# Who turns the row numbers of a scatter into integers: one VectorE cast per batch, or GpSimd before each transfer

## The diff under test

The cast of a whole batch of row numbers from float to integer on VectorE is gone, and `r_placed` is now signalled by the last sum before it. GpSimd casts the column of 128 numbers that one indirect DMA needs itself, 64 small copies in all. The copy of transfer n + 1 stands before transfer n, except at the two places where a batch begins. A new semaphore `x_row` counts the copies, and each transfer waits for its own.

```diff
+            def row_number(n):
+
+                t, k = divmod(n, TOP_K)
+                for b, (low, high) in enumerate(BATCHES):
+                    if n == TOP_K * low:
+                        pool.wait_ge(sem("r_placed"), b + 1)
+                nc.gpsimd.tensor_copy(row_place[:, k, t:t + 1], pos[:, k, t:t + 1]).then_inc(sem("x_row"), 1)
+
             def send(t, k):
 
+                n = TOP_K * t + k
+                if n == 0:
+                    row_number(0)
+                if n + 1 < TOP_K * TILES and TOP_K * BATCHES[1][0] not in (n, n + 1):
+                    row_number(n + 1)
+                elif n == TOP_K * BATCHES[1][0]:
+                    row_number(n)
+                    row_number(n + 1)
+                pool.wait_ge(sem("x_row"), n + 1)
                 nc.gpsimd.indirect_dma_start(out=sorted_dram, out_offset=bass.IndirectOffsetOnAxis(ap=row_place[:, k, t:t + 1], axis=0),
                                              in_=xf_all[:, t, :], in_offset=None, bounds_check=UNUSED - 1,
                                              oob_is_err=False).then_inc(sem("x_sent"), 16)
@@
                 for b, (low, high) in enumerate(BATCHES):
                     if t == low:
-                        pool.wait_ge(sem("r_placed"), b + 1)
                         pool.wait_ge(sem("d_xfa"), high)
@@
                 for k in range(TOP_K):
                     mine = rt[1 + k][:, tiles, :]
                     then(nc.vector.tensor_tensor(mine, mine, place_of[:, tiles, :], ALU.mult))
-                    then(nc.vector.tensor_reduce(pos[:, k, tiles], mine, AX.X, ALU.add))
-                nc.vector.tensor_copy(row_place[:, :, tiles], pos[:, :, tiles]).then_inc(sem("r_placed"), 1)
+                    ins = nc.vector.tensor_reduce(pos[:, k, tiles], mine, AX.X, ALU.add)
+                    if k < TOP_K - 1:
+                        then(ins)
+                ins.then_inc(sem("r_placed"), 1)
                 then(nc.vector.tensor_tensor(next_row[b + 1][:], total, next_row[b][:], ALU.add))
```

## The program it belongs to

```python
x = x + _L0_ffn_ref(_L0_cond_ref(x, ...), W_fc, W_proj)
x = x + _L1_ffn_ref(_L1_cond_ref(x, ...), ...)

# inside _L1_ffn_ref, after its own small attention block:
xf = _rmsnorm(X, g2).reshape(-1, d)
rw = jax.nn.softmax(xf @ Wr.T + expert_bias, axis=-1)
topw, topi = jax.lax.top_k(rw, TOP_K)            # TOP_K = 2 of 8 experts
topw = jax.nn.softmax(topw, axis=-1)
combine = jnp.sum(one_hot(topi, 8) * topw[..., None], axis=1)
shared = _swiglu(xf, sW1, sW2, sW3)
h = silu(einsum('td,efd->etf', xf, eW1)) * einsum('td,efd->etf', xf, eW3)
eo = einsum('etf,edf->etd', h, eW2)
return X + shared + einsum('te,etd->td', combine, eo)
```

## The kernel as it stood

| what | value |
| --- | --- |
| median of 3 runs | 1438.91 us (1438.79 to 1440.34) |
| profiled execution, own time | 1436.87 us |
| span of the profile | 1434.5 us |
| TensorE (PE) busy over the span | 1294.6 us, 90% |
| VectorE (DVE), ScalarE (ACT), GpSimd (POOL) busy | 72%, 63%, 51% |
| indirect DMAs `sorted<-xf_all`, starts | 1103.6 to 1195.1 us |
| their durations, min / median / max | 971 / 973 / 1381 ns |
| casts `row_place<-pos` on DVE | 2, at 1102.4 and 1139.5 us, 183 and 177 ns |
| loads `rows<-sorted`, median from issue to landing | 2.1 us |
| PE busy in the stretch 1160 to 1198 us | 38.0 of 38.0 us |
| PE busy in the stretch 1198 to 1300 us | 101.63 of 102 us |

### Its profile

How to read it: one execution, slowest core, us unless ns; L and a number is a source line. 1 busy time by engine, 2 the same in 40 slices (tenths; PEclk the granted TensorE clock), 3 DMA queues, 4 the chain that set the end, 5 groups by cost and what they waited for, 6 DMA issues and landing times.

```text
span 1434.5 us, 43158 instructions
## 1 busy us (share of the span) xinstructions
PE 1294.6 (90%) x15310; PEld 1148.4 (80%) x15311; DVE 1036.2 (72%) x2136; ACT 899.7 (63%) x2312; POOL 729.1 (51%) x829
## 2 busy tenths in 40 slices
PE   4899999999689999889999999688997889999980
PEld 3799999998579999778888888567886778888870
DVE  4898888888736555787887887778887786555545
ACT  4767777777356666656666666468775654555545
POOL 2555565564435454545445444479874763333330
PEclk9999999999799999999999999899998999999995
DMA  8200000001030000000000000020001633333319
GB/s 231 54 11 8 8 11 8 9 9 38 3 87 1 1 0 1 3 9 10 8 9 9 8 9 11 24 57 15 14 14 49 227 122 100 106 101 100 102 42 351
DMA packets 87015, 71.06 MB, mean 50 GB/s; under 512 B 49981, under 2 KB 80831, under 8 KB 85824
## 3 DMA queue, kind: packets, MB, share of 16 engines
q1 hardware_dynamic: 80320, 51.73, 12.7%
q0 software_dynamic: 6528, 17.05, 3.3%
HBM read 39.47 MB, written 24.02 MB: 44 GB/s over the span
## 4 chain that ended last, share of the span: by engine, by line
PE 59%; issue 19%; POOL 11%; DVE 6%; ACT 3%; DMA 1%; DVEq 0%; ACTq 0%; POOLq 0%; SPq 0%
PE psQ L2341 9%; PE psW L2029 7%; PE psQ L1951 7%; PE psW L2320 5%; POOL pn L760 5%; PE psQ L2142 3%; POOL rq L786 3%; PE psS L2142 3%; PE psW L2130 3%; PE psM L2130 3%; PE psS L2053 2%; PE psT L1980 2%; PE psT L2064 2%; PE psM L2003 2%; PE psT L2309 2%
## 5 line engine op out<-in xcount | busy, mean ns | idle before, releaser
L1951 PE MATMUL psQ<-xT,wq 128*128 128x256 f32 x1536 | 221.6, 295 | 3.5 <-ACT cur L1117 1.8
L2029 PE MATMUL psW<-wout,oT 128*128 128x256 f32 x1536 | 205.1, 291 | 1.0 <-ACT oT L980 1.0
L1951 PEld LDWEIGHTS psQ<-xT,wq 128*128 128x128 f32 x1536 | 201.6, 198 | 4.4 <-issue 2.6
L2029 PEld LDWEIGHTS psW<-wout,oT 128*128 128x128 f32 x1536 | 194.0, 196 | 1.2 <-ACT oT L980 1.2
L2341 PE MATMUL psQ<-W,exT 128*128 (+1 forms) x624 | 172.4, 412 | 0.0
L760 POOL TENSOR_TENSOR pn<-ex,rden 128x1024 f32<-128x1024 f32 x64 | 124.5, 1945 | 43.5 <-DVE rden L1443 43.5
L980 ACT ACTIVATE oT<-psT,small 128x512 fp32r<-128x512 f32 x128 | 81.0, 684 | 91.7 <-PE psT L2064 91.6
L804 POOL TENSOR_TENSOR hT<-hf,hT 128x512 fp32r<-128x512 f32 x64 | 85.7, 1338 | 102.2 <-ACT hT L1113 102.0
L915 POOL DMA_INDIRECT results<-result,idx x72 | 69.9, 972 | 132.6 <-ACT result L1245 129.3
L772 POOL TENSOR_TENSOR masked_bias<-bias_t,negmask 128x1024 f32<-128x1024 f32 x32 | 68.7, 2148 | 132.6 <-DVE ex L1411 132.6
L1370 DVE SCALAR_TENSOR_TENSOR oT<-psT,small,oT 128x512 fp32r<-128x512 f32 x128 | 90.2, 747 | 54.6 <-ACT oT L980 54.6
(11 more groups left out here) (304 smaller groups left out, 3405.2 us busy)
## 6 DMA issues: line engine op xcount, KB each, us to landing
rows<-sorted SPq DMA_DIRECT2D x72, 132.0 KB, 2.1
both<-results SPq DMA_DIRECT2D x8, 1024.0 KB, 11.9
raw_w<-W SPq DMA_DIRECT2D x27, 256.0 KB, 4.8
vv<-vp SPq DMA_DIRECT2D x256, 16.0 KB, 1.8
out<-X SPq DMA_DIRECT2D x8, 512.0 KB, 9.4
X<-x SPq DMA_DIRECT2D x1, 3584.0 KB, 17.8
bvv<-v_all SPq DMA_DIRECT2D x128, 16.0 KB, 1.8
sorted<-rows SPq DMA_DIRECT2D x9, 132.0 KB, 1.8
```

Of the source, the lines that this page charges most:

```text
L1951: mm = nc.tensor.matmul(psQ[:, cc, h * QT:h * QT + QT], wq[w][:, k, c * P:c * P + P], xT[g % 2][u][:, k, :], start=(k == 0 and j == 0), st ...
L2029: mm = nc.tensor.matmul(psW[:, 0:D], oT[u][:, c, :], wout[w][:, c, :], start=(u == 0 and c == 0 and w == 0), stop=(u == 1 and c == CH - 1))
```

## A guess before measuring

TensorE was taken to bound the kernel, with GpSimd almost level. GpSimd's 4.3 us of growth less 1.3 of margin gave a 3.0 us stall: 1438.9 + 3.0 = 1441.9, say 1442 us, range 1438.7 to 1455.

## On the chip

New time over old: 1.0023, so close to no change.

| | before | changed |
| --- | --- | --- |
| median of 37 runs each | 1439.02 us | 1442.82 us |
| lowest and highest | 1434.53, 1442.93 us | 1439.49, 1445.88 us |
| profiled execution, own time | 1436.87 us | 1446.08 us |
| span of the profile | 1434.5 us | 1443.2 us |

The ratio is 1.0023, with a 95% interval of 1.0017 to 1.0029: the changed kernel is slower by about 3.3 us by the ratio (2.4 to 4.2), 3.8 us by the medians. The two profiled executions differ by more, 8.7 us. Most of that arose before anything that the diff touches: the clearing of a `rows` buffer began at 913.51 us before and at 918.42 us after.

What follows compares the result with a forecast made beforehand.

Steps and rivals of the forecast that it cites:

- The stretch behind the transfer at 1160 us has nothing to hide a copy in, and what comes before is swallowed: GpSimd, 1160.09 to 1195.11 us: no real waiting in 35.02 us; small growth of the first 36 transfers vanishes in earlier waits.
- the 9.6 us of waiting: GpSimd's waits for TensorE over all, mostly just before 1160 us, taken as room for the early copies.
- A period grows by 0.16 us, 27 periods give 4.3 us: GpSimd, transfer to transfer: copy 0.24 us plus start 0.02 less 0.10 of issue, over the 27 periods to 1195.11 us.
- The margin is 1.3 us: First load lands about 1200.5 us, TensorE's first routed tile starts about 1201.9; GpSimd's loss beyond this stalls TensorE one for one.
- the load's median landing of 2.1 us: First load, issued at 1198.44 us, was taken to land this much later, at about 1200.5 us.
- Taking two casts from VectorE gives nothing, since the loads hang on GpSimd: VectorE: two removed casts of 0.18 us may bring TensorE forward by some tenths, but not the loads.
- The copy costs about 0.1 us and vanishes in the issue gap: Rival on GpSimd: copy fits the 0.30 us of issue, time stays 1438.9 us; chance of within 0.2%: 0.42.
- a stall of 3.0 us: TensorE before its first routed tile: 4.3 us lost by GpSimd less 1.3 of margin, added to 1438.9 us.

## Review

### Why the prediction was right

- **The main cause.** The changed kernel is slower by 0.23% (0.17 to 0.29) because its 64 one-column copies, the last 24 above all, stand in GpSimd's queue among the 64 indirect DMAs. The first load of sorted rows waits for the last indirect DMA, and TensorE, full otherwise, waits for that load: 2.17 us before the first routed tile in the profile after, nothing in the profile before. With one cast per batch on GpSimd instead of the copies the time was that of before (ratio 1.0002, 0.9988 to 1.0015); with a second copy ahead of each it was 0.56% over it (0.36 to 0.76) and the stall 7.63 us.
- **"The stretch behind the transfer at 1160 us has nothing to hide a copy in, and what comes before is swallowed."** Right, and shown; but the 9.6 us of waiting that it was read from were 4.7 us in truth, since the view counts 14 ordinary gaps of 0.30 us among them. By the prediction's own 0.16 us, 36 transfers would have lost 5.8 us and not all have been swallowed. With copies for the first 40 transfers alone GpSimd's last transfer came 0.31 us later against TensorE's last shared tile (ratio 1.0010, 0.9997 to 1.0023); with copies for the last 24 alone 3.15 us later (ratio 1.0029, 1.0017 to 1.0041), as much as with all 64. With those same 24 copies made in one go ahead of the full stretch, right behind a wait for TensorE, the ratio was 0.9995 (0.9982 to 1.0008).
- **"A period grows by 0.16 us, 27 periods give 4.3 us."** Too large by far. The copy took 0.19 us when nothing disturbed it and the transfer behind it 0.16 of idle time, not 0.20, so the period from one transfer to the next went from 1.28 to 1.34 us. The 27 periods lost 2.56 us, and the 29 from transfer 34 on 3.17, of which only 1.74 are steady growth (26 periods). What I did not see in the diff was transfer 40 (of 64, counted from 0), the first of batch 2: there the copy isn't made one ahead, and the transfer waits 0.68 us behind it, so that this period grew from 1.42 to 1.97 us, 0.55 more. Two more periods, of 1.66 and 1.78 us, had transfers that themselves lasted 1.30 and 1.42 us, and add 0.38 and 0.50; why these were long is open. That 1442 us came so near is partly luck: 27 times the measured 0.06 us less the margin of 1.3 us would have given a stall of 0.3.
- **"The margin is 1.3 us."** That is the time from the landing of the first load to its use by TensorE, before. By what GpSimd lost and TensorE stalled in the profile after (3.17 and 2.17) it was 1.0. I took the load's median landing of 2.1 us; the changed kernel's first load was used 2.62 us after its issue. The margin isn't fixed either: over the profiled executions with a stall, the time from the start of the last transfer to the first routed tile was between 5.52 and 7.53 us.
- **"Taking two casts from VectorE gives nothing, since the loads hang on GpSimd."** Right as far as the runs can tell: with a cast of the same size put back on VectorE as idle work the ratio was 1.0020 (1.0007 to 1.0033), and the stall 2.42 us. A relief of about half a microsecond isn't excluded.
- **"The copy costs about 0.1 us and vanishes in the issue gap."** This was the way to no change. Part of it is true: the 0.30 us of issue between two transfers did shrink, to 0.16, and took in most of the copy. The rest, with the wait at transfer 40 and the two long transfers, was enough.

I predicted 1442 us, from a stall of 3.0 us; 1442.82 us were measured, 3.8 us over before by the medians. The stall in the trace is one execution's, and it is 1.6 us short of the medians' difference, though just 0.2 short of the interval's lower end (2.4 us). Two further kernels whose last transfer came as late against TensorE, one with copies for the last 24 transfers alone and one with idle work on VectorE, stalled 2.76 and 2.42 us in their profiles. Where the rest comes from is open. The spread of landing times is one candidate. The stretch before the transfers is another: the kernel with one cast per batch on GpSimd had no stall in its profile and a median 1.9 us over before, within its interval. The part behind the first routed tile was 0.80 us longer in the profile after (233.24 against 232.44 us), but it varied from 232.27 to 233.58 over the seven profiles with the clock at full speed there.

### What to carry to other kernels

Look for the engine that is level with the busiest one, not only for the busiest one: here GpSimd needed 1.28 us per transfer, 2.56 per tile, and TensorE 2.54 per tile, so a growth of 0.06 us per transfer, one exposed wait and two long transfers reached the end after a margin of one microsecond. A wait that a profile puts down to another engine is room only for what it exceeds the ordinary gap. Small operations that feed a queue of DMAs belong ahead of the full stretch and in one piece: one cast of 24 columns took 0.22 us on GpSimd where 24 casts of one column took 3.40. When work is made one step ahead, look at where the chain of steps begins anew (here at a batch's first transfer), since there its whole latency is paid.

### What the runs showed of the hardware

- A one-column copy from float to integer on GpSimd took 0.19 us between two indirect DMAs, and the indirect DMA behind it began 0.16 us after its end; two indirect DMAs in a row stood 0.30 us apart. When the transfer had to wait for a copy just made, the gap was 0.68 us behind two such copies and 0.81 behind one cast of 24 columns.
- A transfer that GpSimd had to wait for began 0.81 us after the end of what released it in three different cases: TensorE's transpose (ended at 1156.73 us, transfer 34 began at 1157.54, before), the cast on GpSimd (ended at 1171.02, transfer 40 began at 1171.83, with one cast per batch), and the transpose with a copy in between (ended at 1162.46, transfer 34 began at 1163.27, after). In the last case the copy cost nothing. The very first transfer took longer, 0.98 us behind its cast.
- From the start of the last indirect DMA on GpSimd to the first load that waited for it, it was 3.33 to 3.35 us in five of the eight profiled executions, and 4.12, 4.41 and 5.32 in the other three. By the chain that ended last in the profile after, the transfer landed 2.44 us after its start, and SyncE issued the load 0.89 us later. In the three late executions the landing took 3.23, 3.52 and 4.42 us, and SyncE's part was again 0.89. The Trainium skill, in DMA: Bandwidth & Descriptors, section "Anatomy of one DMA — SWDGE (gpsimd) path", gives for a DMA issued from GpSimd a fixed part of about 2.0 us, the same for every size, and a part by bytes, which makes an estimate of 2.3 us for the 128 rows of 1056 bytes here. The 2.44 us agree nearly; the three late ones are longer than the page leads one to expect.
- A stall of 2.17 us left TensorE's granted clock at 1.00. After the stall of 7.63 us the granted clock was 0.50 (1.2 GHz) in the next 4 us and cost 1.75 us more. The Trainium skill tells in TensorE: Matmul & The Clock Gate, section "HAM oscillation — how this bites in real kernels", of a TensorE that comes back from a wait for a DMA at the lower clock; the longer stall here agrees. The shorter one kept its clock, and it is shorter than the waits that the section tells of.
